# Logarithm and exponential on 2048 columns an instruction, and eight chunks' statistics staged into the Sobel phase

### Which function is being tuned?

```python
# layer 0: x = x + sobel(_gn(x));  layer 1: x = x + log_exp(_gn(x))
def _gn(v, G=32, eps=1e-5):
    g = v.reshape(B_, G, C_ // G, H_, W_)
    m = jnp.mean(g, axis=(2, 3, 4), keepdims=True)
    s = jnp.var(g, axis=(2, 3, 4), keepdims=True)
    return ((g - m) / jnp.sqrt(s + eps)).reshape(v.shape)
# sobel: 3x3 filters gx and gy per channel, zero padding
    return jnp.sqrt(gx * gx + gy * gy + EPS)
# log_exp: E is 64x64
    xr = jax.nn.relu(x) + 0.1
    logx = jnp.log(xr)
    out = jnp.exp(jnp.einsum('bihw,ij->bjhw', logx, E)) + bias
```

### What was edited?

ScalarE handles two chunks in one instruction: `log_two` and `exp_two` work on 2048 columns, for which the two `work` tiles, the two halves of `pair_sum` and the four PSUM tiles are laid out as neighbouring pairs. Only chunks 0 and 1 (logarithm) and 30 and 31 (exponential) stay single.

The next image's chunks 12 to 19 are loaded a second time: during phase A they come into `late`, where VectorE takes their statistics, one 512-column instruction after each of 16 steps; then `late` is loaded with chunks 24 to 31 as before. Their regular load over the stored chunks remains, but without statistics. The `box` tile takes four chunks (20 to 23) and not two, so `boxed_in` is waited for at 32 and not at 16. What remains to be taken from `image` in phase B are chunks 0 to 11 and not 0 to 21, and `LAG` goes from 10 to 12.

```diff
-    BOXED = EARLY - 2
-    LAG = LATE + 2
+    BOXED = EARLY - RING
+    FRONT = BOXED - LATE
+    LAG = LATE + RING
...
                 sp.wait_ge(late_in, n * LATE_IN + LATE_IN)
                 for g in range(LATE // GROUP):
+                    load(n + 1, (FRONT + g * GROUP) // 2, late[:, g * GROUP * N:(g + 1) * GROUP * N], GROUP // 2, stage_loaded)
+                sp.wait_ge(bn_done, n * CH + CH + LATE)
+                for g in range(LATE // GROUP):
                     load(n + 1, (EARLY + g * GROUP) // 2, late[:, g * GROUP * N:(g + 1) * GROUP * N], GROUP // 2, late_loaded)
...
-                load(n + 1, BOXED // 2, box_flat[:, 0:2 * N], 1, boxed_loaded)
+                load(n + 1, BOXED // 2, box_flat[:, 0:RING * N], RING // 2, boxed_loaded)
...
-                with sp.Fori(0, EARLY // 4 - 1) as t:
+                with sp.Fori(0, BOXED // 4) as t:
                     for v in range(2):
                         replace(2 * t + v, t, v)
-                replace(EARLY // 2 - 2, EARLY // 4 - 1, 0)
-                stored(n, EARLY // 4 - 1, 1)
-                sp.wait_ge(boxed_loaded, n * 16 + 16)
-                sp.dma_start(place(BOXED, 2), box_flat[:, 0:2 * N]).then_inc(boxed_in, 16)
-                store(n, EARLY // 2 + 1, 1)
+                for v in range(2):
+                    stored(n, BOXED // 4, v)
+                    if v == 0:
+                        sp.wait_ge(boxed_loaded, n * 16 + 16)
+                    sp.dma_start(place(BOXED + 2 * v, 2), box_flat[:, 2 * v * N:(2 * v + 2) * N]).then_inc(boxed_in, 16)
+                    store(n, EARLY // 2 + v, v)
...
+                def stage_stats(i, odd):
+                    if more:
+                        if not odd:
+                            dve.wait_ge(stage_loaded, n * LATE_LOADED + LATE_LOADED)
+                        i = v.bn_stats(bn[:, bass.ds(FRONT * (BN * STAT) + i * STAT, STAT)], late[:, bass.ds(i * BANK, BANK)])
+                        if odd:
+                            i.then_inc(bn_done, 1)
...
-                with dve.Fori(0, CH // 4 - 1) as t:
+                for j in range(4):
+                    step(4 + j, j)
+                with dve.Fori(0, LATE // 2) as t:
                     for j in range(4):
-                        step(4 * t + 4 + j, j)
+                        step(4 * t + 8 + j, j)
+                        stage_stats(4 * t + j, j % 2)
+                with dve.Fori(2 + LATE // 2, CH // 4) as t:
+                    for j in range(4):
+                        step(4 * t + j, j)
...
-                with dve.Fori(0, (CH - LAG - 2) // 4) as t:
+                with dve.Fori(0, FRONT // 4) as t:
                     for j in range(4):
                         add_exp(n, 4 * t + j + LAG, (j + LAG) % 4)
                         early_stats(4 * t + j, t, j // 2, j % 2)
-                add_exp(n, CH - 2, (CH - 2) % 4)
-                for k in range(CH - 2 - LAG, CH - LAG):
-                    early_stats(k, k // 4, k // 2 % 2, k % 2)
+                for k in range(LAG + FRONT, CH):
+                    add_exp(n, k, k % 4)
+                    if more and k == CH - 3:
+                        x_aggregate(n + 1)
+                    if more and k == CH - 2:
+                        x_group(n + 1)
                 if more:
-                    x_aggregate(n + 1)
-                add_exp(n, CH - 1, (CH - 1) % 4)
-                if more:
-                    x_group(n + 1)
-                    dve.wait_ge(boxed_in, n * 16 + 16)
+                    dve.wait_ge(boxed_in, n * 32 + 32)
...
+            def log_two(n, k, h):
+                act.wait_ge(clamped, n * CH + k + 2)
+                a.activation(log_pair[h], log_pair[h], ACT.Ln, bias=log_bias[:, 0:1], scale=scale_y[:, 0:1]).then_inc(logged, 2)
+
+            def exp_two(n, k, h):
+                act.wait_ge(mixed, n * CH + k + 2)
+                a.activation(psum_pair[h][:], psum_pair[h][:], ACT.Exp).then_inc(exped, 2)
...
                 log(n, 0, 0)
                 log(n, 1, 1)
-                exp(n, 0, 0)
-                log(n, 2, 2)
-                exp(n, 1, 1)
-                log(n, 3, 3)
-                exp(n, 2, 2)
+                log_two(n, 2, 1)
+                exp_two(n, 0, 0)
                 with act.Fori(0, CH // 4 - 1) as t:
-                    for j in range(4):
-                        k = 4 * t + 4 + j
-                        log(n, k, j)
-                        exp(n, k - 1, (j + 3) % 4)
+                    for h in range(2):
+                        k = 4 * t + 4 + 2 * h
+                        log_two(n, k, h)
+                        exp_two(n, k - 2, 1 - h)
+                exp(n, CH - 2, 2)
                 exp(n, CH - 1, 3)
```

More of the change, by code:

```diff
@@ L39, in build @@
     assert 2 * C == P and HALF % (2 * ROWS) == 0 and BANK % W == 0 and EARLY % 4 == 0 and LATE % GROUP == 0
-    assert (CH - LAG - 2) % 4 == 0 and BN == 2
+    assert FRONT % 4 == 0 and LAG + FRONT + 2 <= CH and BN == 2
     with ExitStack() as ctx:
@@ L46, in ps @@
         def ps(name):
-            return [ctx.enter_context(nc.psum_tensor(f"{name}{u}", [P, N], F32)) for u in range(4)]
+            return ctx.enter_context(nc.psum_tensor(name, [P, 2 * N], F32))
         def sem(name):
@@ L54, in build @@
         box = sb("box", [P, RING * ROWS, W + 1])
-        work = [sb(f"work{i}", [P, N])[:] for i in range(2)]
+        work_pair = sb("work_pair", [P, 2 * N])
+        work = [work_pair[:, i * N:(i + 1) * N] for i in range(2)]
         top_box = sb("top_box", [P, 1, W + 1])
@@ L78, in build @@
         log_bias = sb("log_bias", [P, 1])
-        psum = ps("psum")
+        psum_pair = [ps("psum0"), ps("psum1")]
+        psum = [psum_pair[z // 2][:, z % 2 * N:(z % 2 + 1) * N] for z in range(4)]
         p_buf = work
@@ L84, in build @@
         pair_flat = pair_sum.rearrange("p u r w -> p u (r w)")
-        logs = [work[0], work[1], pair_flat[:, 0, 0:N], pair_flat[:, 1, 0:N]]
+        log_pair = [work_pair[:], pair_sum.rearrange("p u r w -> p (u r w)")[:, 2 * ROWS * (W + 2) - 2 * N:]]
+        logs = [log_pair[z // 2][:, z % 2 * N:(z % 2 + 1) * N] for z in range(4)]
         const_in = sem("const_in")
@@ L91, in build @@
         chunk_in = [sem("chunk_in0"), sem("chunk_in1")]
+        stage_loaded = sem("stage_loaded")
         late_loaded = sem("late_loaded")
@@ L97, in build @@
         FIRST_IN = [(EARLY // GROUP + 1) // 2 * 16, EARLY // GROUP // 2 * 16]
-        PAIR_IN = [EARLY // 4 * 16, (EARLY // 4 - 1) * 16]
+        PAIR_IN = BOXED // 4 * 16
         PAIR_OUT = CH // 4 * 16
@@ L206, in replace @@
                     stored(n, quad, v)
-                    sp.wait_ge(chunk_in[v], n * PAIR_IN[v] + (16 * quad + FIRST_IN[v]))
+                    sp.wait_ge(chunk_in[v], n * PAIR_IN + (16 * quad + FIRST_IN[v]))
                     load(n + 1, pair, place(2 * pair, 2), 1, chunk_in[v])
                     store(n, pair + 2, v)
-                with sp.Fori(0, EARLY // 4 - 1) as t:
+                with sp.Fori(0, BOXED // 4) as t:
                     for v in range(2):
                         replace(2 * t + v, t, v)
-                replace(EARLY // 2 - 2, EARLY // 4 - 1, 0)
-                stored(n, EARLY // 4 - 1, 1)
-                sp.wait_ge(boxed_loaded, n * 16 + 16)
-                sp.dma_start(place(BOXED, 2), box_flat[:, 0:2 * N]).then_inc(boxed_in, 16)
-                store(n, EARLY // 2 + 1, 1)
+                for v in range(2):
[4 more added lines that the diff above has]
+                    store(n, EARLY // 2 + v, v)
                 for pair in range(EARLY // 2, PAIRS):
@@ L240, in pair_rows @@
             def pair_rows(n, k, u):
-                if not (isinstance(k, int) and k < 2):
+                if k >= 2:
                     pool.wait_ge(p_ready, n * CH + k - 1)
@@ L258, in rest_of_pairs @@
             def rest_of_pairs(n):
-                with pool.Fori(0, EARLY // 2 - 2) as t:
-                    for u in range(2):
-                        pair_rows(n, 2 * t + 2 + u, u)
+                for k in range(2, FRONT - 1):
+                    pair_rows(n, k, k % 2)
+                for v in range(2):
+                    pool.wait_ge(chunk_in[v], n * PAIR_IN + FIRST_IN[v])
+                for k in range(FRONT - 1, EARLY - 2):
+                    pair_rows(n, k, k % 2)
                 pair_rows(n, EARLY - 2, 0)
@@ L264, in rest_of_pairs @@
                 pair_rows(n, EARLY - 1, 1)
[L265 to L268, removed]
+                for k in range(EARLY, CH - 1):
+                    pair_rows(n, k, k % 2)
                 pool.wait_ge(padded, n * PADS + PADS)
@@ L278, in _ @@
                 clamps(n)
-                pool.wait_ge(bn_done, n * CH + CH + LAG + 3)
+                pool.wait_ge(bn_done, n * CH + CH + LATE + LAG + 3)
                 pool.wait_ge(mixed, n * CH + CH - 1)
@@ L370, in add_root, with phase_a @@
                 dve.wait_ge(rooted, n * CH + k + 1)
```

(26 more changed lines are left out.)

### Where does the old version spend its time?

How to read it: one execution, slowest core, us unless ns; L and a number is a source line. 1 busy time by engine, 2 the same in 40 slices (tenths; PEclk the granted TensorE clock), 3 DMA queues, 4 the chain that set the end, 5 groups by cost and what they waited for, 6 DMA issues and landing times.

```text
span 3841.4 us, 40590 instructions
## 1 busy us (share of the span) xinstructions
PE 3480.9 (91%) x7808; PEld 1404.5 (37%) x7808; DVE 3574.1 (93%) x4576; ACT 3321.1 (86%) x3745; POOL 2132.4 (56%) x1032
## 2 busy tenths in 40 slices
PE   4989989899898998989989799898998989899898
PEld 1424334243343433434334243343433334333343
DVE  8989999999999999999999899999999989899995
ACT  3988979899798997989979799798997979979798
POOL 3646556465564655547455465554645546455463
PEclk9999999999999999999999999999999999999999
DMA  5072270823608045090550905509064180632704
GB/s 222 0 294 111 110 296 1 322 82 145 261 12 355 38 187 218 12 372 21 204 202 23 361 21 200 205 23 382 0 238 167 59 347 0 256 149 79 283 0 175
DMA packets 87247, 618.01 MB, mean 161 GB/s; under 512 B 9664, under 2 KB 12096, under 8 KB 12096
## 3 DMA queue, kind: packets, MB, share of 16 engines
q1 hardware_dynamic: 87232, 617.88, 41.0%
HBM read 270.76 MB, written 268.44 MB: 140 GB/s over the span
## 4 chain that ended last, share of the span: by engine, by line
DVE 48%; issue 16%; DMA 16%; ACT 8%; PE 7%; DVEq 4%; SPq 1%; ACTq 0%
DVE box L341 14%; DVE image L371 12%; DMA out<-image 12%; DVE work L360 6%; DVE psum L366 6%; DMA image<-x 4%; DVE bn L294 4%; PE psum L630 4%; DVE image L424 3%; DVE work L356 1%; PE psum L620 1%; ACT work L544 1%; ACT psum L504 1%; ACT pair_sum L544 1%; ACT psum L548 1%
## 5 line engine op out<-in xcount | busy, mean ns | idle before, releaser
L243 POOL TENSOR_TENSOR pair_sum<-image 128x1024 f32 (+1 forms) x512 | 1561.4, 3050 | 998.8 <-DVE work L360 484.1
L593 PE MATMUL psum<-box,plus 128*128 128x512 f32 x2048 | 1098.8, 618 | 0.6 <-DVE box L341 0.6
L603 PE MATMUL psum<-box,minus 128*128 128x512 f32 x1792 | 915.4, 592 | 0.0
L424 DVE TENSOR_TENSOR image<-psum,image 128x1024 f32 (+1 forms) x512 | 618.3, 1210 | 103.4 <-ACT psum L548 103.4
L500 ACT ACTIVATE work<-work 128x1024 f32<-128x1024 f32 x512 | 540.9, 1057 | 190.7 <-DVE work L360 126.8
L371 DVE SCALAR_TENSOR_TENSOR image<-psum,bias_sb,image 128x1024 f32 (+1 forms) x512 | 651.4, 1272 | 21.2 <-ACT psum L509 21.2
L341 DVE TENSOR_TENSOR box<-pair_sum 128x1028 f32<-128x1028 f32 x512 | 623.1, 1217 | 7.4 <-ACT pair_sum L493 7.4
L360 DVE TENSOR_TENSOR work<-box 128x1024 f32<-128x1024 f32 x384 | 595.5, 1551 | 0.0
L509 ACT ACTIVATE psum<-psum,eps_sobel,sx 128x1024 f32<-128x1024 f32 x512 | 591.1, 1154 | 0.0
L548 ACT ACTIVATE psum<-psum 128x1024 f32<-128x1024 f32 x512 | 516.2, 1008 | 63.8 <-PE psum L630 46.7
L514 ACT ACTIVATE psum<-image,sx 128x1024 f32 (+1 forms) x512 | 566.5, 1107 | 3.1 <-DVE image L371 3.1
(11 more groups left out here) (63 smaller groups left out, 2245.3 us busy)
## 6 DMA issues: line engine op xcount, KB each, us to landing
out<-image SPq DMA_DIRECT2D x256, 1024.0 KB, 9.0
image<-x SPq DMA_DIRECT2D x165, 1024.0 KB, 8.2
late<-x SPq DMA_DIRECT2D x30, 2048.0 KB, 9.8
image<-late SPq DMA_DIRECT2D x60, 1024.0 KB
image<-x SPq DMA_DIRECT2D x8, 2048.0 KB, 11.1
box<-x SPq DMA_DIRECT2D x15, 1024.0 KB, 4.8
image<-box SPq DMA_DIRECT2D x15, 1024.0 KB, 7.3
image<-x SPq DMA_DIRECT2D x32, 64.0 KB, 2.6
```

What stands on the lines that cost most here:

```text
L243: nc.gpsimd.tensor_tensor(pair_sum[:, u, :, 1:W + 1], rows3(k), rows3(k, ahead=1), ALU.add).then_inc(pairs_done, 1)
L424: v.tensor_tensor(rows(k), psum[z][:], rows(k), ALU.add).then_inc(final, 1)
L593: nc.tensor.matmul(dst, plus[:], box[:, r:r + BROWS, 1:W + 1], start=True, stop=False)
L603: i = nc.tensor.matmul(dst, minus[:], box[:, r - 1:r - 1 + BROWS, 0:W], start=False, stop=True)
```

### How fast was the old version?

| | before |
|---|---|
| median of 3 runs | 3851.35 us (3826.15 to 3860.42) |
| the profiled execution's own time | 3843.19 us |
| span of its profile | 3841.4 us |
| VectorE (DVE) busy | 3574.1 us, 93% |
| TensorE (PE) busy | 3480.9 us, 91% |
| ScalarE (ACT) busy | 3321.1 us, 86% |
| GpSimd (POOL) busy | 2132.4 us, 56% |
| bytes moved by DMA | 618.01 MB, mean 161 GB/s |
| logarithm (L544), 1024 columns | 1228 ns |
| exponential (L548), 1024 columns | 1008 ns |
| copy out of `box` into the image (L218), issue to landing | 7.3 us |

### What happened to the run time?

The edit cost 2.6% of the run time.

| | before | after |
|---|---|---|
| median | 3850.94 us (4 runs, 3826.15 to 3860.42) | 3939.51 us (4 runs, 3923.74 to 3950.9) |
| span of the profile | 3841.4 us | 3938.8 us |
| VectorE busy | 3574.1 us | 3488.0 us |
| ScalarE busy | 3321.1 us | 3232.3 us |
| bytes moved | 618.01 MB | 696.68 MB |

The ratio is 1.0262, 95% interval 1.0221 to 1.0304: slower by 2.6%, 89 us between the medians. The forecast was 3980 us (3890 to 4020).

The account below looks back on a forecast made before the run. It took VectorE to bound phase A and transfers to bound phase B. 15 images x 9.6 us = +144 us, phase B unchanged, last image saving some 8 us: 3851 + 136, about 3985 us; forecast 3980 us, between 3890 and 4020 us.

Parts of the forecast that it names:

- the next phase A can't begin before that copy: End of phase B: VectorE must wait for the copy of pair 11, landing at 1944.1 us; next box sum at 1946.51 us.
- phase B's gain at nothing: Phase B: can gain 2.4 us at most, first stores start about 2 us later, so counted as unchanged.
- Its premise: Phase B before the change: bound by the transfers, its chain running through stores and loads of 9 to 10 us each.
- Its strongest other way: Phase B: copies land earlier, it ends 20 us sooner, kernel takes about 3700 us; chance of faster 0.1.
- The later first store: Phase B: first stores start about 2 us later, from two exponentials at once and more statistics between the early adds.
- some 8 us in the image that loads nothing after it: Last image: without loads or staged statistics, it saves some 8 us.
- the prediction's estimate: ScalarE: fixed share of an instruction about 0.2 us, so wide instructions save some 6 us of its work.
- The mis-sized term: Phase A: 16 moved statistics instructions add 16 x 0.6 = 9.6 us per image, nothing hiding them; +144 us over 15 images.

### Why was the prediction right in its direction and its account of phase B, and too large for phase A?

**Main cause: the 16 statistics instructions moved into phase A are paid there, and the work taken out of phase B did not shorten it, because VectorE cannot start the next image before the copies out of the `box` tile have landed, and those stand in the chain of stores and loads.** In phase A the statistics cost 3.7 us an image, 55 us of the 97 us by which the profiles differ. In phase B the last add ends 6.8 us sooner with the change (80.4 us after the phase's start, 87.3 before), but phase B takes 90.1 us and not 88.8. In each of 15 images VectorE now stands still in front of the first box sum, for 9.6 us on the mean, until the copy of pair 11 (the second copy out of `box`) has landed. With the two copies reading another tile, so that VectorE need not wait, and with all transfers kept, the kernel took 3805.0 us, 0.8% less than the kernel before; the changed kernel takes 2.6% more. The prediction said exactly this, that the next phase A can't begin before that copy, and put phase B's gain at nothing; measured were 1.3 us more.

**Its premise, that the transfers bind phase B already before the change, was too strong.** It was read from the image with the longest phase B (92.3 us). Before, VectorE waited for loads for 2.9 us of a phase B on the mean; in three images it waited for none, and they took 85.50 us. It was the change that put the transfers in front, since VectorE's own path came down to 80.4 us. The forecast does not suffer by that, as it went by the landing of the copy. Its strongest other way, phase B 20 us shorter and 3700 us in all if the copies land earlier, did not come: they landed 3.5 us later, and even with that wait taken away phase B was only 8.4 us shorter than before.

**The later first store was foreseen.** The prediction had the first stores about 2 us later; it was 2.6 us, and the wide instructions alone give the same delay. The copy of pair 11 came 3.8 us later in the changed kernel, but with the wide instructions alone 0.9 us earlier, so the first store's delay need not pass through the chain of transfers in full.

**Wide logarithm and exponential help only the last image.** The prediction counted them as off the path, except for some 8 us in the image that loads nothing after it. The end was 5.7 us shorter, and alone on the kernel before they gave 3860.37 us, a ratio of 1.0076: they take work from ScalarE and make VectorE's path through phase B 2.1 us longer. Two chunks in one instruction save 2 x 1.228 - 2.084 = 0.37 us for a logarithm and 2 x 1.008 - 1.863 = 0.15 us for an exponential, where the prediction's estimate was 0.2 us for either.

**The mis-sized term: the price of the statistics moved into phase A.** The step of the prediction was "16 x 0.6 = 9.6 us per image, with nothing there to hide them", from VectorE's 120.00 busy of 120 us. Measured were 16 x 0.23 = 3.7 us: a step, the work on one chunk, went from 4.44 to 4.67 us. Busy time held a wait. VectorE's difference of two box sums took 1.57 us in 336 of its 384 instructions of 1024 columns in the kernel before, because it began 0.5 us before the end of GpSimd's row addition; with that addition cut to three of four rows it took 1.21 us, and the kernel took 3751.02 us. The statistics instruction moves the difference behind GpSimd's addition, so 0.37 us of its 0.60 us go into a wait that was there anyhow. That is saved only once: with two statistics instructions a step took 5.26 us and the kernel 4084.48 us.

The Trainium skill, SBUF — State Buffer, section "Who interferes with whom", says that VectorE and GpSimd share a pair of SBUF ports under an exclusive lock, and that a VectorE `tensor_tensor` with both inputs in SBUF contends with GpSimd's reads. The trace agrees in kind: the difference, which has two inputs in SBUF, is 0.36 us longer when it begins before GpSimd's addition has ended.

**What the prediction left out: TensorE's clock.** In both kernels TensorE begins phase A of images 2 to 16 at a granted clock of 0.50, which is 1.2 GHz. Before, its warming matmuls run straight into the first matmuls of the phase, and of the first 8.5 us it spends 2.1 us at that clock. In the changed kernel it stands still between the two while VectorE waits for the copy (9.89 us in one image), and spends 6.0 us at it. The second step of phase A then took 6.8 us and not 5.0, 1.8 us an image. More warming matmuls to fill the wait gained nothing as a whole (3937.85 us), since they ended too early in some images and too late in others; in the one image where the gap was down to 0.79 us the clock was at 1.00 and the step took 4.46 us in place of 7.20.

**The sum.** Predicted: 15 x 9.6 - 8 = 136 us. In the profiles: 15 x 16 x 0.23 = 55 us for the staged statistics, 14 x 1.8 + 2.8 = 28 us for the slower starts of phase A, 20 us for phase B, 6 us less at the end, which makes 97, as the spans differ (97.4 us). (The prediction's own sum, 3851 + 136, is 3987; it wrote about 3985 and forecast 3980.) That the forecast is off by 40 us and not by more is partly luck: the statistics were put 89 us too high, and 48 us of slower starts and of phase B, which stood in no term, made up for half of it.

Not settled: why the chain of transfers from the first store to the copy of pair 11 takes anything from 60 to 70 us in images of one execution (its mean was 65.4 us before and 66.6 after), and the 0.8% of the wide instructions alone.

### What carries over to other kernels?

When a change takes compute out of a phase, look for the wait that ends last there after the change, not before it: here VectorE finished 6.8 us sooner and then waited 9.6 us for a copy that landed 3.5 us later than in the kernel before. If a tile serves as staging room in one phase and as work room in the next, the copy out of it bounds the turn between them, however little it moves. And an engine that is busy for 100% of a stretch may still hold waits: where one instruction takes longer than others of its shape (1.57 us beside 1.21), see which other engine ends just then.

### What did the runs show of the hardware?

- A VectorE addition with both inputs in SBUF that began 0.5 us before the end of a GpSimd addition took 1.57 us, alone 1.21 us; the wait is counted as busy. So GpSimd, busy for only 56% of the span, still made the steps longer: with a quarter of its addition left out the kernel took 2.0% less (1.7 to 2.4%). The kernel before shows the same the other way round, though no run tests it: of GpSimd's 512 additions the 480 that began while VectorE's box sum (both inputs in SBUF) was running took 2.76 to 3.29 us, the other 32 took 2.34 to 2.36 us.
- With eleven warming matmuls before it, TensorE's granted clock came down with a gap of 3.49 us (0.55 in three us of the phase's start) and in another image with one of 2.08 us (0.61), and stayed at 1.00 through one of 0.79 us. With two, right before the first matmuls and without a gap, the clock was still at 0.50 when phase A began, and the second step grew by 0.48 us for each us that it stayed there.
- On ScalarE the time of one more column was the same for logarithm and exponential, (2084 - 1228) / 1024 = 0.836 ns and (1863 - 1008) / 1024 = 0.835 ns; what an instruction costs besides its columns was 0.37 us for the logarithm (SBUF, with scale and bias from tiles) and 0.15 us for the exponential (in PSUM).
